# The byte comparison of a message-passing kernel: from two tensors to one tensor and a column

## The chip, the cores and the metric

The kernel runs on one core of a Trainium2 chip. The metric is the time of one execution on the device in microseconds (us). Engines are called as in the profile: PE (matrix products), PEld (its weight loads), DVE, ACT, POOL and SP; they run side by side, each through its own instructions in order, and wait for each other on semaphores.

## The reference, cut to what matters

A graph has 6250 nodes with 128 features and 206,250 directed edges, sorted by destination. Each edge carries 64 attributes.

```
h       = relu(layernorm(x))
deg     = max(number of edges into a node, 1)
weight  = (deg[src] * deg[dst]) ** -0.5
message = (h[src] + relu(attr @ W1e + b1e) @ W2e + b2e) * weight
agg     = segment_sum(message, dst)
out     = mlp((1 + eps) * h + agg) + h
y       = x + out * rsqrt(mean(out**2) + 1e-6) * rms_w
```

Everything is float32 at the kernel's edges. What the change touches is one step on the way to `deg[src] ** -0.5` of each edge.

## The kernel before, in words

The edges are cut into tiles of 128 and the tiles into 48 steps of 34. In each step 18 tiles are "dense": the rows h[src] and the degree factor of their edges are picked out by matrix products with one-hot matrices. The other 16 are "gathered": POOL issues one indirect DMA for each (L1025), 128 table rows at a time. Steps are unrolled; `one(c, u)` of each engine writes its instructions of step c, in five phases p = 0 to 4, and u = c % 2 picks the half of a double buffer.

A node number is split as 49 * low + high. `s_kp` and `s_parts` hold the degree factors as a table of 128 rows (low) by 49 columns (high). For a dense tile the factor of its 128 edges comes in three instructions:

- `turn_low` (L1234, DVE): the low parts of the edges stand as bytes, one copy in each of the 128 partitions (`low_b`). Comparing each byte with the partition's own number (`part_f`, one float32 in each partition) gives a one-hot matrix of 128 rows by 256 edges, in float16 (`low_t`). One instruction does the two tiles of a pair; a step has nine pairs, and `low_t` is a ring of four.
- `look` (L1064, PE): the one-hot matrix as weights, `s_parts` as moving data: 98 columns for each edge in PSUM.
- `pick_s` (L1264, DVE): keeps the one column that is the edge's high part, and sums it into `s_d`.

This runs one step ahead of the rest: in phase p of step c, DVE turns the pairs that PE looks up in phase p + 1 for step c + 1 (in phase 4, the first two pairs of step c + 2). `LOOKS = [0, 2, 4, 6, 8, 9]` says how many pairs a phase has: two, in the last phase one.

The rest of a phase on DVE, in the order of `one` in `pass_vector`: the one-hot codes of a pair of tiles (`pair`, L1248, two instructions, and L1245 for every third pair), `turn_low`, scalings and comparisons of the selection matrices (L1294, L1256, L1280), `pick_s`, the codes of one more pair. PE, in a phase: `edge_mlp` (L1045, L1051), `count_pair` of an odd pair (L1099), `look`, some of the 49 matrix products of `spread_rows` (L1110), `count_pair` of an even pair. `count_pair` p waits for DVE's codes of pair p and for ACT's copy (`keep_counts`, L1193) of pair p - 1. ACT alternates those copies with the relu of `edge_mlp` (L1185). The dense sums (L1077) stand in phase 4, the gathered ones (L1089) in phase 1 of the next step. POOL's gathers are held back to a fixed place in this order (two waits in `pass_gpsimd`): each waits for a `count_pair` or a `keep_counts` of the step before.

SP loads the bytes of step c (`low_src`, L996) as one row sent to all partitions, once DVE has turned the last pair of step c - 2; they are first read one step later. Before the loop, DVE makes the bytes from the source numbers (L603 to L609) in a 128 by 864 layout, and SP writes them to `low_src` in DRAM (L279) and loads two steps of them (L923).

Of the kernel before, what the change touches and what calls it, by code (L numbers as in the profile page):

```python
# [5 lines left out]
F16 = mybir.dt.float16  # L6
BF16 = mybir.dt.bfloat16
I32 = mybir.dt.int32
U8 = mybir.dt.uint8
ALU = mybir.AluOpType  # L10
# [28 lines left out]
GROUP_G = [0, 4, 8, 12]  # L39
TILES = -(-E // 128)  # L40
S = -(-TILES // (TS - 1)) - 1
SHORT = S * TS - TILES
# [31 lines left out]
ACCW = N + 2 * WIN  # L74
ROWP = -(-S * TD * 128 // 128)
MASKED = -4096.0
# [7 lines left out]
def build(nc, t):  # L84
    ctx = ExitStack()
    with ctx:
# [7 lines left out]
        s_kp = nc.dram_tensor("s_kp", (1, NBLK, NB), F32).ap()  # L94
        low_src = nc.dram_tensor("low_src", (S, TD * 128), U8).ap()

# [47 lines left out]
        outside = sb("outside", [128, 8], BF16)  # L144
        arena = sb("arena", [128, 28288])
        bank2 = [ctx.enter_context(nc.psum_tensor(f"bank{2 * i}_{2 * i + 1}", [128, 1024], F32)) for i in range(4)]
# [6 lines left out]
        def take(*dims):  # L153
            size = 1
            for d in dims:
                size *= d
            o[0] += size
            assert o[0] <= 28288, o[0]
            return arena[:, o[0] - size:o[0]]
# [63 lines left out]
        loop.scratch = strip_words[:, 0:S * TD].rearrange("p (s t) -> p s t", s=S)  # L223
        loop.low_b = take(2 * TD * 128 // 4).bitcast(U8).rearrange("p (u e) -> p u e", u=2)
        loop.low_t = take(RL * 2 * 128 // 2).bitcast(F16).rearrange("p (r t e) -> p r t e", r=RL, t=2)
        loop.code_oh = take(PB * 2 * NBLK * WS // 2).bitcast(F16).rearrange("p (u t k w) -> p u t k w", u=PB, t=2, w=WS)
# [20 lines left out]
        def begin_sync(sp):  # L247
# [30 lines left out]
            sp.wait_ge(low_src_ready, 1)  # L278
            sp.dma_start(low_src.rearrange("s e -> (s e)").rearrange("(p r) -> p r", p=128), src_row16).then_inc(low_src_out, 16)  # L279
            sp.wait_ge(s_kept, 1)  # L280
# [637 lines left out]


def load_low(sp, loop, low_src, loaded):  # L920

    for c in range(2):
        sp.dma_start(loop.low_b[:, c, :], low_src[c:c + 1, :].broadcast_to((128, TD * 128))).then_inc(loaded, 16)  # L923


def edge_pass(nc, t, loop, table, s_kp, low_src, T16, acc, rel_s, rel_d, lo_h, iota_l, hi_f, code, s_parts, off, base_f, base_i,
# [7 lines left out]
    with ExitStack() as st:  # L934
# [45 lines left out]
        def pass_sync(sp):  # L980
            def one(c, u):
                if not live(c):
                    return

                def attributes(q):
                    if c >= 2:
                        sp.wait_ge(z_ps, (c - 2) * NPH + ATTR_PHASES[q + 1])
                    pairs = slice(ATTR_PAIRS[q], ATTR_PAIRS[q + 1])
                    sp.dma_start(attr[:, u, pairs, :], t["attr"][c, :, pairs, :]).then_inc(attr_in[u][q], 16)

                if c < 2:
                    for q in range(AP):
                        attributes(q)
                    return
                sp.wait_ge(low_t_ready, (c - 1) * UL)
                sp.dma_start(low_b[:, u, :], low_src[c:c + 1, :].broadcast_to((128, TD * 128))).then_inc(low_in[u], 16)  # L996
                attributes(0)
                attributes(1)
                attributes(2)
            steps(sp, one)  # L1000

            sp.wait_ge(z_ps, S * NPH)
            sp.dma_start(loop.early_s, s_kp[:, 0:EARLY, :].broadcast_to((128, EARLY, NB))).then_inc(early_in, 16)
            sp.dma_start(loop.early_rows, table.rearrange("(p k) d -> p k d", k=NBLK)[:, 0:EARLY, :]).then_inc(early_in, 16)
            sp.wait_ge(low_t_ready, S * UL)
            load_low(sp, loop, low_src, first_in)
            sp.wait_ge(first_in, 32)
            sp.wait_ge(early_in, 32)
# [26 lines left out]
        def pass_tensor(pe):  # L1035
# [19 lines left out]
            def look(c, p):  # L1055

                first, last = LOOKS[p], LOOKS[p + 1]
                pe.wait_ge(low_t_ready, c * UL + last)
                if not (isinstance(c, int) and c * UL + first < 1):
                    pe.wait_ge(s_ready, c * UL + first)  # L1060
                for k in range(first, last):
                    for j in range(2):
                        at = (2 * (k - first) + j) * LK
                        mm = nc.tensor.matmul(look_ps[:, at:at + LK], low_t[:, (c * UL + k) % RL, j, :], s_parts[:, :],  # L1064
                                              start=True, stop=True)
                mm.then_inc(looked, 1)
# [159 lines left out]
        def pass_vector(v):  # L1226

            def turn_low(c, u, k):

                if k == 0 and c >= 2:  # L1230
                    v.wait_ge(low_in[u], (c - u) * 8)
                if c * UL + k >= RL:
                    v.wait_ge(looked, look_of(c * UL + k - RL))
                nc.vector.tensor_tensor(low_t[:, (c * UL + k) % RL, :, :].rearrange("p t e -> p (t e)"), low_b[:, u, 2 * k * 128:(2 * k + 2) * 128],  # L1234
                                        part_f[:, 0:1].broadcast_to((128, 256)), ALU.is_equal).then_inc(low_t_ready, 1)

# [215 lines left out]
```

## Time and profile before

| | us |
|---|---|
| median of 3 runs | 1422.81 |
| lowest and highest | 1418.84, 1429.44 |
| the profiled execution | 1418.27 |
| its span, first to last instruction | 1416.5 |
| what lies around the span | 1.8 |
| granted clock of PE | 0.973 of full |
| PE busy | 1108.7 |
| DVE busy | 1050.7 |
| POOL busy | 890.3 |
| ACT busy | 713.7 |

The profile's page gives busy time over the whole span. The loop over steps fills it from about 104 us to about 1350 us; in front of it stand the node statistics and the tables, behind it the node network. No engine is busy all the time: what sets the pace inside the loop has to be read from the waits and from the order of instructions.

### The profile page before, as it was taken

Reading aid. Unit: us, or ns where it says so; the run is one execution under the profiler, and the core shown is the slowest. Engines: PE = TensorE matmul, PEld = TensorE weight load, DVE = VectorE, ACT = ScalarE, POOL = GpSimd, SP = SyncE. Lnnn points to the kernel's source line nnn. Section 1 sums busy time; section 2 is a strip of 40 time slices with the busy share of each in tenths; the row PEclk is TensorE's granted clock in tenths of the full one; section 3 lists DMA queues with packets and bytes.
Section 4 is the critical chain, followed back from the end, with each engine's and each line's share of the span. In section 5 each row is a group of like instructions: output and inputs, shape, how many; then the busy total and the mean of one; then the engine's idle time right before and its main releaser. Section 6 shows DMA issues by size and latency. Waiting matters only on the chain. (4 is left out here: it accounts for less than half of the span.)

```text
span 1416.5 us, 34517 instructions
## 1 busy us (share of the span) xinstructions
PE 1108.7 (78%) x12051; PEld 834.7 (59%) x12051; DVE 1050.7 (74%) x4594; ACT 713.7 (50%) x1313; POOL 890.3 (63%) x790
## 2 busy tenths in 40 slices
PE   0517888888887888788888888887887888878886
PEld 0505666666665665566666666665665666656664
DVE  6897777677786687677777777776776877867638
ACT  7545445455454454455454454554454544544525
POOL 1155766677676676666677666675666676666535
PEclk9998999999998999999999999999999999999998
DMA  5053333333333333333333333333333333332154
GB/s 192 0 213 86 97 93 98 106 91 92 108 95 94 93 98 93 91 93 86 105 97 97 91 98 107 85 98 88 85 94 104 96 94 91 95 96 80 34 212 170
DMA packets 60617, 142.92 MB, mean 101 GB/s; under 512 B 16819, under 2 KB 24550, under 8 KB 60064
## 3 DMA queue, kind: packets, MB, share of 16 engines
q1 hardware_dynamic: 35504, 88.05, 19.5%
q0 software_dynamic: 23936, 49.45, 14.1%
q10 hardware_dynamic: 1008, 3.21, 0.6%
q8 instruction: 100, 1.64, 0.5%
q14 instruction: 69, 0.57, 0.1%
HBM read 134.06 MB, written 6.57 MB: 99 GB/s over the span
## 5 line engine op out<-in xcount | busy, mean ns | idle before, releaser
L1025 POOL DMA_INDIRECT arena<-node_rows,idx x748 | 847.2, 1133 | 414.1 <-issue 194.2
L1193 ACT ACTIVATE arena<-bank 128x686 f16<-128x686 f32 x432 | 392.8, 909 | 484.6 <-PE bank L1099 334.3
L1264 DVE SCALAR_TENSOR_TENSOR arena<-iota_h,hi_f,bank 128x98 f32<-128x98 f32 x864 | 224.2, 315 | 309.7 <-remote 211.3
L1099 PE MATMUL bank<-arena 128*128 128x343 f16 x864 | 227.5, 345 | 143.9 <-ACT arena L1193 105.6
L1110 PE MATMUL bank<-t_words,arena 128*126 128x256 f16 x2352 | 318.4, 279 | 21.9 <-issue 16.7
L1248 DVE TENSOR_SCALAR arena<-iota_c,code 128x343 f16<-128x343 f16 x864 | 304.7, 428 | 0.1
L1185 ACT ACTIVATE arena<-bank 128x512 f32<-128x512 f32 (+1 forms) x432 | 226.4, 571 | 154.3 <-PE bank L1051 104.7
L1110 PEld LDWEIGHTS bank<-t_words,arena 128*126 128x126 f16 x2352 | 260.0, 139 | 34.8 <-issue 33.5
L1051 PE MATMUL bank<-w1e,arena 64*128 64x128 f32 x3264 | 230.2, 277 | 3.1 <-issue 3.1
L1051 PEld LDWEIGHTS bank<-w1e,arena 64*128 64x128 f32 x3264 | 224.6, 194 | 8.4 <-issue 4.4
L1099 PEld LDWEIGHTS bank<-arena 128*128 128x128 f16 x864 | 80.7, 133 | 216.7 <-issue 184.5
L1234 DVE TENSOR_TENSOR arena<-arena,part_f 128x256 f16<-128x256 uint8 x432 | 163.2, 416 | 0.8 <-DVE t_words L621 0.6
L1064 PE MATMUL bank<-s_parts,arena 128*128 128x98 f16 x864 | 79.6, 211 | 38.5 <-DVE arena L1234 22.1
L1256 DVE TENSOR_TENSOR arena<-rel_s,iota_s 128x128 f32<-128x128 f32 (+1 forms) x432 | 105.6, 284 | 0.0
L1064 PEld LDWEIGHTS bank<-s_parts,arena 128*128 128x128 f16 x864 | 61.5, 99 | 73.6 <-issue 29.2
L1077 PE MATMUL bank<-arena 128*32 128x128 f32 x1728 | 86.0, 290 | 22.5 <-issue 22.5
L1089 PE MATMUL bank<-arena 128*32 128x256 f32 x1536 | 100.9, 382 | 0.8
L1045 PE MATMUL bank<-bias_split,ones_bf 64*128 64x512 bf16 (+2 forms) x480 | 87.4, 361 | 0.0
L1077 PEld LDWEIGHTS bank<-arena 128*32 128x32 f32 x1728 | 56.0, 114 | 43.9 <-issue 36.8
L1245 DVE TENSOR_TENSOR arena<-lo_h,iota_l 128x768 f16<-128x768 f16 x144 | 79.6, 553 | 2.7 <-PE bank L1099 2.7
L1264 DVE DVE_READ_ACCUMULATOR arena<-iota_h,hi_f,bank 128x1 f32 x864 | 73.7, 85 | 0.0
L1089 PEld LDWEIGHTS bank<-arena 128*32 128x32 f32 x1536 | 52.4, 109 | 32.0 <-issue 7.0
(199 smaller groups left out, 851.1 us busy)
## 6 DMA issues: line engine op xcount, KB each, us to landing
arena<-in_attr SPq DMA_DIRECT2D x48, 512.0 KB
arena<-in_attr SPq DMA_DIRECT2D x48, 448.0 KB
arena<-low_src SPq DMA_DIRECT2D x50, 288.0 KB, 8.2
arena<-node_rows,idx POOLq DMA_INDIRECT x748
arena<-in_attr SPq DMA_DIRECT2D x48, 128.0 KB
node_rows<-arena SPq DMA_DIRECT2D x1, 3160.5 KB, 8.9
arena<-in_x ACTq DMA_DIRECT2D x7, 448.0 KB, 10.7
arena<-in_x SPq DMA_DIRECT2D x6, 512.0 KB, 13.9
```

Source lines behind the costliest of these rows:

```text
L1025: nc.gpsimd.indirect_dma_start(out=edge_rows[:, u, j, 0:ROW], out_offset=None, in_=table, in_offset=bass.IndirectOffsetOnAxis(ap=idx[:, c, ...
L1051: mm = nc.tensor.matmul(z_bank[:, at:at + D], attr[rowsof, u, pair, :], w1e[rowsof, :], start=False, stop=j == len(pairs) - 1)
L1064: mm = nc.tensor.matmul(look_ps[:, at:at + LK], low_t[:, (c * UL + k) % RL, j, :], s_parts[:, :], start=True, stop=True)
L1077: mm = nc.tensor.matmul(sum_d_ps[g * GW:(g + 1) * GW, :], sel_d[:, first + g, :], r_d[:, first + g, :], start=k == 0, stop=k == UD - 1 - g ...
L1089: mm = nc.tensor.matmul(sum_g_ps[g * GW:(g + 1) * GW, :], sel_g[:, first + g, :], edge_rows[:, u, first + g, 1:XW], start=i == 0, stop=i = ...
L1099: mm = nc.tensor.matmul(pair_bank[:, j * 512:j * 512 + CW], low_oh[:, (u + 2 * p // LB) % 2, :, 2 * p % LB + j], code_oh[:, p % PB, j, :, ...
L1110: mm = nc.tensor.matmul(x_sum[0:XC, 0:2 * D], strip[:, u, k, :], T16[:, k, :], start=k == 0, stop=k == NBLK - 1)
L1185: nc.scalar.activation(out.rearrange("p (j o) d -> p o j d", o=2), z[:, :, j0:j0 + n // 2, :], ACT.Relu).then_inc(r_ready, 1)
L1193: nc.scalar.activation(strip[:, u, :, 2 * p * W:2 * p * W + 2 * W].rearrange("p k (t w) -> p t k w", t=2), pair_bank[:, :].rearrange("p (t ...
L1234: nc.vector.tensor_tensor(low_t[:, (c * UL + k) % RL, :, :].rearrange("p t e -> p (t e)"), low_b[:, u, 2 * k * 128:(2 * k + 2) * 128], par ...
L1248: ins = nc.vector.tensor_scalar(code_oh[:, p % PB, j, :, 0:W], iota_c[:, :].rearrange("p (k w) -> p k w", w=W), code[:, column(c), 2 * p + ...
L1264: ins = nc.vector.scalar_tensor_tensor(out=loop.picked[:, at:at + LK], in0=iota_h[:, :], scalar=hi_f[:, column(c), at_slot], in1=look_ps[: ...
```

## The change

The bytes of a pair of tiles are laid out anew and compared by another instruction.

- Layout: the 256 bytes of a pair are filled up with two zeros to 258 and cut into three rows of 86; each row gets one more byte behind it, so a row is 87 bytes long and a pair 261. A step has 9 * 261 = 2349 bytes in place of 2304. The host lays them out; the bytes are made in a 128 by 881 layout in place of 128 by 864, and the load of a step takes 2349 bytes to each partition.
- Instruction: `tensor_scalar` with the partition's number as a scalar operand, in place of `tensor_tensor` with that number as a second tensor, repeated. It reads three rows of 86 bytes (the 87th is skipped) and writes one run of 258 float16 to `low_t`, whose rows are 258 long; `look` reads the first and the second 128 of them.
- The arena is 32 words longer; the buffers behind `low_b` and `low_t` move up by 28 words.

Counts, order and waits of all instructions stay.

```diff
+LOW_ROWS, LOW_RUN = 3, 86
+LOW_PAIR = LOW_ROWS * (LOW_RUN + 1)
+LOW_STEP = UL * LOW_PAIR
+LOW_OUT = LOW_ROWS * LOW_RUN
-ROWP = -(-S * TD * 128 // 128)
+ROWP = -(-S * LOW_STEP // 128)
...
-        low_src = nc.dram_tensor("low_src", (S, TD * 128), U8).ap()
+        low_src = nc.dram_tensor("low_src", (128, ROWP), U8).ap()
...
-        loop.low_b = take(2 * TD * 128 // 4).bitcast(U8).rearrange("p (u e) -> p u e", u=2)
-        loop.low_t = take(RL * 2 * 128 // 2).bitcast(F16).rearrange("p (r t e) -> p r t e", r=RL, t=2)
+        loop.low_b = take(2 * -(-LOW_STEP // 4)).bitcast(U8).rearrange("p (u e) -> p u e", u=2)[:, :, 0:LOW_STEP].rearrange(
+            "p u (k a r) -> p u k a r", k=UL, a=LOW_ROWS)
+        loop.low_t = take(RL * LOW_OUT // 2).bitcast(F16).rearrange("p (r e) -> p r e", r=RL)
...
+def low_of_step(low_src, c):
+
+    run = low_src.rearrange("p r -> (p r)")[c * LOW_STEP:(c + 1) * LOW_STEP]
+    return run.unsqueeze(0).broadcast_to((128, LOW_STEP))
...
-                sp.dma_start(low_b[:, u, :], low_src[c:c + 1, :].broadcast_to((128, TD * 128))).then_inc(low_in[u], 16)
+                sp.dma_start(low_b[:, u, :, :, :].rearrange("p k a r -> p (k a r)"), low_of_step(low_src, c)).then_inc(low_in[u], 16)
...
-                        mm = nc.tensor.matmul(look_ps[:, at:at + LK], low_t[:, (c * UL + k) % RL, j, :], s_parts[:, :],
+                        mm = nc.tensor.matmul(look_ps[:, at:at + LK], low_t[:, (c * UL + k) % RL, j * 128:(j + 1) * 128], s_parts[:, :],
...
-                nc.vector.tensor_tensor(low_t[:, (c * UL + k) % RL, :, :].rearrange("p t e -> p (t e)"), low_b[:, u, 2 * k * 128:(2 * k + 2) * 128],
-                                        part_f[:, 0:1].broadcast_to((128, 256)), ALU.is_equal).then_inc(low_t_ready, 1)
+                nc.vector.tensor_scalar(low_t[:, (c * UL + k) % RL, :].rearrange("p (a r) -> p a r", a=LOW_ROWS), low_b[:, u, k, :, 0:LOW_RUN],
+                                        part_f[:, 0:1], None, ALU.is_equal).then_inc(low_t_ready, 1)
```

## Rows read from the trace of the kernel before

**Rows 1.** The page, busy us of an engine (share of the span) and its instructions.

```profile
PE 1108.7 (78%) x12051; PEld 834.7 (59%) x12051; DVE 1050.7 (74%) x4594; ACT 713.7 (50%) x1313; POOL 890.3 (63%) x790
```

**Rows 2.** Waits, all engines: who waited for whom: us in total, times, longest.

```profile
PE bank L1099 <- ACT arena L1193: 105.6, 130, 3.4
...
PE bank L1099 <- DVE arena L1248: 9.6, 26, 1.2
...
PE bank L1064 <- DVE arena L1264: 8.9, 4, 2.8
...
DVE arena L1264 <- remote: 211.3, 63, 6.7
DVE arena L1264 <- PE bank L1064: 97.9, 69, 4.5
```

**Rows 3.** One line's instructions: duration min/median/max in ns, first and last start in us.

```profile
L1234 DVE TENSOR_TENSOR arena<-arena,part_f x432: 398/416/439, 92.4 to 1319.3; 128x256 f16<-128x256 uint8 x144
...
L1248 DVE TENSOR_SCALAR arena<-iota_c,code x864: 412/428/453, 104.4 to 1342.2; 128x343 f16<-128x343 f16 x173
```

**Rows 4.** Groups of DVE instructions by line and shape: count, busy us, mean ns, idle us before.

```profile
L1256 DVE TENSOR_TENSOR arena<-rel_s,iota_s 128x128 f32<-128x128 f32 x384 | 95.1, 292 | 0.0
L1245 DVE TENSOR_TENSOR arena<-lo_h,iota_l 128x768 f16<-128x768 f16 x144 | 79.6, 553 | 2.7 <-PE bank L1099 2.7
...
L1294 DVE TENSOR_TENSOR arena<-arena 128x128 f32<-128x128 f32 x192 | 46.6, 286 | 0.0
...
L1323 DVE TENSOR_SCALAR arena<-iota,off 128x128 f32<-128x128 f32 x96 | 22.9, 282 | 0.0
...
L1342 DVE TENSOR_SCALAR rel_s<-rel_s 128x1632 f32<-128x1632 f32 x1 | 1.0, 1004 | 0.0
...
L610 DVE CAST lo_h<-code 128x864 f16<-128x864 int32 x1 | 0.9, 873 | 0.0
...
L1343 DVE TENSOR_SCALAR rel_d<-rel_d 128x864 f32<-128x864 f32 x1 | 0.6, 605 | 0.0
```

**Rows 5.** Timeline, us 845 to 855, one step: start, duration, what, [idle before <-releaser].

```profile
845.13 0.32 DVE L1264 SCALAR_TENSOR_TENSOR arena<-iota_h,hi_f,bank 128x98 f32<-128x98 f32 x1 [0.44 <-PE bank L1064]
...
847.76 0.74 DVE L1234 TENSOR_TENSOR arena<-arena,part_f 128x256 f16<-128x256 uint8 x2
...
850.92 1.33 DVE L1248 TENSOR_SCALAR arena<-iota_c,code 128x343 f16<-128x343 f16 x4
851.70 0.54 PE L1099 MATMUL bank<-arena 128*128 128x343 f16 x2 [0.33 <-DVE arena L1248]
...
852.80 1.09 ACT L1185 ACTIVATE arena<-bank 128x512 f32<-128x512 f32 x2 [1.71 <-PE bank L1051]
...
853.77 0.91 ACT L1193 ACTIVATE arena<-bank 128x686 f16<-128x686 f32 x1
...
854.83 0.51 PE L1099 MATMUL bank<-arena 128*128 128x343 f16 x2 [0.88 <-ACT arena L1193]
```

**Rows 6.** Timeline, us 97 to 103, DVE and POOL ahead of the first step.

```profile
97.01 1.16 POOL L1025 DMA_INDIRECT arena<-node_rows,idx  x1 [0.30 <-issue]
97.38 0.76 DVE L1234 TENSOR_TENSOR arena<-arena,part_f 128x256 f16<-128x256 uint8 x2
...
98.47 0.94 POOL L1025 DMA_INDIRECT arena<-node_rows,idx  x1 [0.30 <-issue]
...
101.72 0.84 DVE L907 TENSOR_SCALAR code<-code 128x864 f32<-128x864 f32 x1
```

**Rows 7.** Waits of POOL: us in total, times, longest.

```profile
POOL arena L1025 <- PE bank L1099: 118.2, 79, 4.5
POOL arena L1025 <- ACT arena L1193: 55.5, 39, 11.1
POOL arena L1025 <- remote: 38.9, 37, 1.8
```

**Rows 8.** The page, DMA issues: count, KB each, median us from issue to landing.

```profile
arena<-low_src SPq DMA_DIRECT2D x50, 288.0 KB, 8.2
```

More of the change, by code:

```diff
@@ L40 @@
 TILES = -(-E // 128)
+LOW_ROWS, LOW_RUN = 3, 86
+LOW_PAIR = LOW_ROWS * (LOW_RUN + 1)
+LOW_STEP = UL * LOW_PAIR
+LOW_OUT = LOW_ROWS * LOW_RUN
+assert 256 <= LOW_OUT
 S = -(-TILES // (TS - 1)) - 1
@@ L144, in build @@
         outside = sb("outside", [128, 8], BF16)
-        arena = sb("arena", [128, 28288])
+        arena = sb("arena", [128, 28320])
         bank2 = [ctx.enter_context(nc.psum_tensor(f"bank{2 * i}_{2 * i + 1}", [128, 1024], F32)) for i in range(4)]
@@ L157, in take @@
             o[0] += size
-            assert o[0] <= 28288, o[0]
+            assert o[0] <= 28320, o[0]
             return arena[:, o[0] - size:o[0]]
@@ L278, in begin_sync @@
             sp.wait_ge(low_src_ready, 1)
-            sp.dma_start(low_src.rearrange("s e -> (s e)").rearrange("(p r) -> p r", p=128), src_row16).then_inc(low_src_out, 16)
+            sp.dma_start(low_src, src_row16).then_inc(low_src_out, 16)
             sp.wait_ge(s_kept, 1)
@@ L917, in load_numbers @@
     sp.dma_start(loop.idx.rearrange("p s t -> p (s t)"), t["src_g"]).then_inc(loaded, 16)
+def low_of_step(low_src, c):
+    run = low_src.rearrange("p r -> (p r)")[c * LOW_STEP:(c + 1) * LOW_STEP]
+    return run.unsqueeze(0).broadcast_to((128, LOW_STEP))
 def load_low(sp, loop, low_src, loaded):
     for c in range(2):
-        sp.dma_start(loop.low_b[:, c, :], low_src[c:c + 1, :].broadcast_to((128, TD * 128))).then_inc(loaded, 16)
+        sp.dma_start(loop.low_b[:, c, :, :, :].rearrange("p k a r -> p (k a r)"), low_of_step(low_src, c)).then_inc(loaded, 16)
 def edge_pass(nc, t, loop, table, s_kp, low_src, T16, acc, rel_s, rel_d, lo_h, iota_l, hi_f, code, s_parts, off, base_f, base_i,
@@ L1431 @@
     laid["src_d"] = dense.transpose(2, 0, 1).reshape(128, S * TD)
-    laid["src_row"] = dense.reshape(128, ROWP)
+    of_pairs = _np.pad(dense.reshape(S, UL, 256), ((0, 0), (0, 0), (0, LOW_OUT - 256))).reshape(S, UL, LOW_ROWS, LOW_RUN)
+    of_pairs = _np.pad(of_pairs, ((0, 0), (0, 0), (0, 0), (0, 1))).reshape(S * LOW_STEP)
+    laid["src_row"] = _np.pad(of_pairs, (0, 128 * ROWP - S * LOW_STEP)).reshape(128, ROWP)
     laid["src_g"] = src[tile_of_slot[:, TD:]].transpose(2, 0, 1).reshape(128, S * TG)
```

## The prediction

> **What bounds the kernel now.** I read the busy times first, then the waits, then one step of the timeline. PE is busy for 1108.7 of 1416.5 us and DVE for 1050.7, so neither is full on the average [rows 1]. The waits say which of them is late for the other [rows 2]: DVE's `pick_s` stands still for 211.3 + 97.9 = 309.2 us until PE has looked the pairs up, which is 6.4 us in each of 48 steps. PE waits for DVE's codes for 9.6 us, for `pick_s` for 8.9, and for ACT's copy of the counts for 105.6. So inside the loop PE's ordered work and its exchange with ACT set the pace, and DVE comes after. A step takes (1319.3 - 92.4) / 48 = 25.6 us [rows 3].
>
> DVE has one place in a step where it is late. In the shown step it waits 0.44 us in phase 1 (845.13) and then works without a pause through two comparisons (847.76) to the codes of pair 7, the first two of the four instructions at 850.92. PE waits 0.33 us for these at 851.70 and 0.88 us for ACT at the next `count_pair`, 854.83 [rows 5]. All of PE's waits of the first kind are 26, of 9.6 us [rows 2]. The second wait takes up what the first one loses: it ends with ACT's copy from 853.77, which comes behind the relu from 852.80, and that one waited for `edge_mlp`, not for pair 7 [rows 5].
>
> **The change part by part.** *The comparison.* 432 instructions of 416 ns [rows 3] go and 432 others come, of a shape that the trace does not have. Its price has four parts, from rows of its kind.
> - A `tensor_scalar` on float32 costs 1004 ns for 1632 elements and 605 for 864 [rows 4]: 399 / 768 = 0.52 ns an element and 605 - 449 = 156 fixed.
> - With one scalar for each partition, 128 elements cost 282 [rows 4] in place of 156 + 67 = 223, so such a scalar is 59 more.
> - Bytes do not run at the pace of float16 in a `tensor_tensor`: 128 float32 elements cost 292 and 768 float16 553 [rows 4], 0.41 ns an element more; from those 128 to the 256 bytes at 416 [rows 3] it is 124 / 128 = 0.97.
> - So the new instruction is between 156 + 59 + 258 * 0.52 = 349 ns and 156 + 59 + 258 * 1.04 = 483. The codes' `tensor_scalar`, whose rows are uneven like these (343 elements in, 49 rows of 7 out), gives a higher end: if its 428 [rows 3] hold 0.52 ns an element, it has 250 fixed, and 250 + 268 = 518.
>
> Which pace? One-source instructions on 4-byte elements at 0.52 ns are held when POOL issues gathers: L907 took 840 and L610 873, where the same 864 elements cost 605 elsewhere [rows 4, 6]. The codes run beside those gathers 864 times and stay between 412 and 453 [rows 3], so their pace is of another kind, the float16 one. Bytes have no such pace, and their rows split unevenly as the codes' do (three rows in, one run of 258 out). I take 483 ns: 67 more than now, the slower instruction. The range keeps 349 (66 less) and 518 (102 more).
>
> Over the run that is 432 * 67 = 28.9 us of DVE time, 0.60 a step. *Its cover* is DVE's own waiting of 6.4 us a step [rows 2]. Behind the long wait of phase 4 come four comparisons up to the wait of phase 1: 0.27 later, and the shown wait of 0.44 takes that. From there to pair 7 come two: PE's 0.33 becomes 0.46, and PE's next 0.88 shrinks by as much [rows 5]. The three others end in the wait of phase 4. If that cover is gone (a step without the wait for ACT), PE loses 2 * 67 ns; in all 26 places that is 3.5 us, in none 0. I take 1.0, nearer to none, since the row of the next wait is the larger one.
>
> *Ahead of the loop* the comparisons stand in line with `look` and `pick_s` and nothing hides them: the row at 97.38 is one of six such (five of two, one of one, 92.4 to 105 us) [rows 6]; 11 * 67 ns = 0.7 us. Making the bytes for 881 columns in place of 864 is four instructions of 17 * 0.52 = 9 ns more: 0.04.
>
> *The loads.* 50 loads of 288 KB land after 8.2 us in the median [rows 8]; 2% more bytes make it 8.4, an estimate from that row. They are issued a step of 25.6 us ahead of their first reader. Rows that start at odd addresses are not in the trace: bounds 0 and twice the time, 16.4, still hidden; I take 0. What SP queues behind them, the attributes, keeps its place. *The ring and the buffers behind it* move by 112 bytes; instructions that read them stay the same, 0 taken, and nothing in the trace prices it.
>
> *POOL.* A gather beside two old comparisons took 1.16 us, the next one, with none beside it, 0.94 [rows 6]. The new instruction has one tensor less to read, so these 0.22 may go: 216 pairs, 47.5 us of POOL's time at most. None of it is on the path: `scale_gathered` (L1294), which waits for gathers, has 0.0 us idle in front of it [rows 4], and POOL itself waits 118.2 + 55.5 + 38.9 = 212.6 us for its places in the order of PE and ACT [rows 7]. I take 0.
>
> **The sum.** 1418.3 for the profiled execution, + 1.0 in the loop + 0.7 ahead of it = 1420.0 us. The median of the runs is 4.5 above that execution, so the forecast for a median is 1424.5 us: no change.
>
> **The rivals.** *DVE becomes the bound* (slower). Place: the run from phase 4's wait to pair 7. It decides once four comparisons use up the wait of phase 1, 0.44 / 4 = 110 ns each, and two more the wait for ACT, 0.88. At 518 ns the first is nearly so. Then all of 28.9 us shows: 1447 for the profiled execution, 1452 as a median; at 518 ns 44 us, 1467. For it: in that run DVE has hardly a gap, and PE does wait at its end. Against it: 309 us of waiting elsewhere, and PE's next wait, which is ACT's. Chance 0.14.
>
> *The instruction runs at 0.52 ns* (faster). 349 ns; pair 7 comes 0.13 earlier, 26 * 0.13 = 3.4 us, and 0.7 ahead of the loop: 1414 for the profiled execution, 1419 as a median; if every comparison showed, 28.5 us, 1394. Against it: held ones, at + 235 ns (L907), would eat the gain at one in four. The Trainium skill ("VectorE: DVE Perf Modes", "Mode 2×_2P — use both read ports for one tensor") gives `tensor_scalar` two elements a cycle from SBUF, but only where the outermost counts of source and destination are both even or equal; by the first half of it the price is 349, by the second, 3 against 258, it is the slow one. The codes' row agrees with the second half as far as it goes. Chance 0.14, of it 0.03 for over 1%.
>
> *POOL's freed time counts* (faster). Up to 47.5 us, 1371 and 1375; already a third of it would be more than 1%. The Trainium skill ("SBUF — State Buffer", "Who interferes with whom") says that a DVE instruction with two SBUF inputs gets in the way of GpSimd's reads, and one with a single input outside the two-port modes does not; the 1.16 against 0.94 agrees. Against it: the idle 0.0 in front of L1294 and POOL's own waits. Chance 0.05.
>
> *The instruction costs what the old one did*, because the fixed part and the scalar weigh less than rows of other shapes say: 1418 and 1423. Chance 0.05.
>
> **How the numbers follow.** 0.62 is left for the forecast. About 1%, 14 us, is what a measurement of this kernel tells from no change; three runs of it lay 10.6 us apart. Faster by that: 0.05 for POOL, 0.03 for the fast pace, 0.02 for spread: 0.10. Slower: 0.13 of the 0.14, and 0.02 for odd addresses and moved buffers: 0.15. Within: 0.75. The range goes from 1409, under the fast pace's median with the spread of the runs, to 1440, 11 us of the slow rival's 28.9 included; what lies outside is 0.07 below and 0.12 above.
>
> **What would show it.** In the changed kernel's groups, the comparison at about 483 ns with little spread (349 and a spread of 200 means the fast pace, held by POOL). DVE busy up by about 29 us, DVE's waits for `look` down by about as much. PE's waits for the codes up from 9.6 by 3 us, those for ACT down. POOL's gathers shorter in the mean and its waits longer. The forecast is wrong if PE's waits for DVE grow by 10 us or more, or if the gathers' consumer turns out to wait.

## The result, and the profile after

The changed kernel takes 1442.5 us in the median of ten runs (1439.0 to 1446.7), the kernel before 1423.1 (1417.9 to 1444.0): 19.4 us more, a ratio of 1.0137 with an interval of 1.0115 to 1.016. It is slower, and it lies 2.5 us above the end of the range. The profiled execution took 1443.19 us, 24.9 more than that of before, with a span of 1441.5. Lines from the loop on are numbered 12 higher than before (L1234 is L1246, L1264 is L1276, L1099 is L1111, L1193 is L1205, L1025 is L1037).

The page of the changed kernel, busy us of each engine, beside [rows 1]:

```profile
PE 1125.2 (78%) x12051; PEld 840.1 (58%) x12051; DVE 1071.6 (74%) x4594; ACT 714.8 (50%) x1313; POOL 805.8 (56%) x790
```

DVE has 20.9 us more, where about 29 were forecast; POOL has 84.5 less. The comparison by itself, its durations in ns as min/median/max, is the row that answers to the first of [rows 3]:

```profile
L1246 DVE TENSOR_SCALAR arena<-arena,part_f x432: 455/473/502, 92.5 to 1343.3; 128x258 f16<-128x258 uint8 x144
```

473 ns, with little spread, where 483 were forecast: the price came near. The two groups of instructions that changed, count, then busy us and mean ns, then the idle time ahead:

```profile
L1037 POOL DMA_INDIRECT arena<-node_rows,idx x748 | 762.7, 1020 | 523.3 <-issue 183.3
...
L1246 DVE TENSOR_SCALAR arena<-arena,part_f 128x258 f16<-128x258 uint8 x432 | 187.3, 473 | 0.8 <-DVE t_words L627 0.6
```

A gather takes 1020 ns in the mean, before 1133. Now the waits, beside [rows 2] and [rows 7], in us, times and the longest:

```profile
DVE arena L1276 <- remote: 217.0, 76, 5.1
...
POOL arena L1037 <- PE bank L1111: 149.9, 123, 4.2
...
PE bank L1111 <- ACT arena L1205: 131.7, 134, 2.7
POOL arena L1037 <- ACT arena L1205: 125.7, 52, 11.1
...
DVE arena L1276 <- PE bank L1076: 95.5, 67, 4.8
...
POOL arena L1037 <- remote: 59.8, 49, 1.7
...
PE bank L1111 <- DVE arena L1260: 9.9, 30, 0.6
...
PE bank L1076 <- DVE arena L1276: 9.2, 4, 2.9
```

DVE's waits for `look` are 217.0 + 95.5 = 312.5 us, before 309.2: the comparisons took 20.9 us more and none of it came out of these waits. PE waits for DVE's codes for 9.9 us (9.6) and for `pick_s` for 9.2 (8.9): DVE is not late for it. What has grown is PE's wait for ACT's copy, from 105.6 to 131.7. And POOL waits 149.9 + 125.7 + 59.8 = 335.4 us for its places, before 212.6.

Where in a step the time goes shows on the timeline at `count_pair` 3 and the `look` behind it in phase 1. Start and duration in us, first before, in the step whose later part is [rows 5]:

```profile
842.91 1.97 POOL L1025 DMA_INDIRECT arena<-node_rows,idx  x1 [0.30 <-issue]
842.91 0.75 DVE L1234 TENSOR_TENSOR arena<-arena,part_f 128x256 f16<-128x256 uint8 x2
...
844.38 0.54 PE L1099 MATMUL bank<-arena 128*128 128x343 f16 x2
...
844.95 0.90 ACT L1193 ACTIVATE arena<-bank 128x686 f16<-128x686 f32 x1 [0.36 <-PE bank L1099]
...
845.18 0.94 POOL L1025 DMA_INDIRECT arena<-node_rows,idx  x1 [0.30 <-issue]
...
846.00 0.51 PE L1099 MATMUL bank<-arena 128*128 128x343 f16 x2 [0.68 <-ACT arena L1193]
```

and after, in a step of the same kind:

```profile
882.44 0.86 DVE L1246 TENSOR_SCALAR arena<-arena,part_f 128x258 f16<-128x258 uint8 x2
882.45 0.94 POOL L1037 DMA_INDIRECT arena<-node_rows,idx  x1 [0.30 <-issue]
...
883.69 0.95 POOL L1037 DMA_INDIRECT arena<-node_rows,idx  x1 [0.30 <-issue]
...
883.92 0.54 PE L1111 MATMUL bank<-arena 128*128 128x343 f16 x2
...
884.59 0.40 PE L1122 MATMUL bank<-t_words,arena 128*126 128x256 f16 x2
...
885.52 0.90 ACT L1205 ACTIVATE arena<-bank 128x686 f16<-128x686 f32 x1 [1.39 <-PE bank L1111]
885.58 0.32 DVE L1276 SCALAR_TENSOR_TENSOR arena<-iota_h,hi_f,bank 128x98 f32<-128x98 f32 x1 [1.27 <-PE bank L1076]
...
886.57 0.51 PE L1111 MATMUL bank<-arena 128*128 128x343 f16 x2 [1.59 <-ACT arena L1205]
```

Before, the matmuls of `count_pair` 3 end at 844.38 + 0.54 = 844.92 and ACT's copy starts at 844.95. After, they end at 884.46, and ACT, which has nothing else to do, starts at 885.52, 1.06 us later; DVE's `pick_s`, which waits for the `look` right behind, starts at 885.58. PE itself goes on meanwhile: the first two matmuls of `spread_rows` start at 884.59. From `count_pair` 3 to the next one it was 1.62 us and is 2.65. Two things differ on POOL. The gather that starts with the two comparisons took 1.97 us beside `tensor_tensor` and 0.94 beside `tensor_scalar`. So the gather behind it starts at 883.69, 0.77 us ahead of the end of `count_pair` 3, where it started 0.26 us after that end before.

Ends that are seen late can be counted in the whole trace, as the time between the modelled end of the last matmul of a `count_pair`, `look` or `edge_mlp` and the event of its semaphore (the profile works out PE's ends; where nothing is late, the event comes 0.01 to 0.03 us behind). In the steps 3 to 45, `count_pair` 3 is over 0.6 us late in 41 of 43 steps after, in 2 of 42 before. The place of the gather goes with it: in 39 of the 43 steps after, the last gather ahead of this end starts 0.5 to 1.0 us before it, and in all 39 the end is late; before, that is so in one step, which is not late. Over all three kinds, 466 of 863 ends were over 0.3 us late already in the kernel before, 536 of 869 are now.

PE's granted clock does not give the difference. The lower of its two levels (a granted share of 0.5, 1.2 GHz) was granted for 75.9 us of the profiled execution before and for 90.6 us after. PE can have lost half of the 14.7 us more at the most, 7 us, an estimate from these stretches; and e5 below, which is faster than both, has 104.2 us of it.

### The profile page after: what moved, and what is told of

Read it like the earlier page. It is cut to its first block and busy times, and to the rows that moved or that the text cites. A ratio compares the mean times of both kernels' runs of the same rounds, so it can differ in the third digit from the quotient of the medians.

```text
span 1441.5 us, 34517 instructions
## 1 busy us (share of the span) xinstructions
PE 1125.2 (78%) x12051; PEld 840.1 (58%) x12051; DVE 1071.6 (74%) x4594; ACT 714.8 (50%) x1313; POOL 805.8 (56%) x790
## 3 DMA queue, kind: packets, MB, share of 16 engines
q0 software_dynamic: 23936, 49.45, 13.7%
## 5 line engine op out<-in xcount | busy, mean ns | idle before, releaser
L1037 POOL DMA_INDIRECT arena<-node_rows,idx x748 | 762.7, 1020 | 523.3 <-issue 183.3
L1205 ACT ACTIVATE arena<-bank 128x686 f16<-128x686 f32 x432 | 393.1, 910 | 486.7 <-PE bank L1111 316.9
L1276 DVE SCALAR_TENSOR_TENSOR arena<-iota_h,hi_f,bank 128x98 f32<-128x98 f32 x864 | 224.3, 316 | 312.6 <-remote 217.0
L1111 PE MATMUL bank<-arena 128*128 128x343 f16 x864 | 229.3, 348 | 163.2 <-ACT arena L1205 131.7
L1122 PE MATMUL bank<-t_words,arena 128*126 128x256 f16 x2352 | 325.5, 282 | 10.1 <-issue 4.0
L1122 PEld LDWEIGHTS bank<-t_words,arena 128*126 128x126 f16 x2352 | 264.2, 141 | 26.6 <-issue 22.5
L1111 PEld LDWEIGHTS bank<-arena 128*128 128x128 f16 x864 | 81.3, 134 | 238.9 <-issue 213.3
L1246 DVE TENSOR_SCALAR arena<-arena,part_f 128x258 f16<-128x258 uint8 x432 | 187.3, 473 | 0.8 <-DVE t_words L627 0.6
L1076 PE MATMUL bank<-s_parts,arena 128*128 128x98 f16 x864 | 84.2, 214 | 33.2 <-DVE arena L1246 22.2
L1089 PEld LDWEIGHTS bank<-arena 128*32 128x32 f32 x1728 | 56.3, 111 | 58.6 <-issue 49.8
L1276 DVE DVE_READ_ACCUMULATOR arena<-iota_h,hi_f,bank 128x1 f32 x864 | 74.2, 86 | 0.0
L1101 PEld LDWEIGHTS bank<-arena 128*32 128x32 f32 x1536 | 49.0, 109 | 40.3 <-issue 12.7
```

What stands on the lines that cost most here:

```text
L1037: nc.gpsimd.indirect_dma_start(out=edge_rows[:, u, j, 0:ROW], out_offset=None, in_=table, in_offset=bass.IndirectOffsetOnAxis(ap=idx[:, c, ...
L1089: mm = nc.tensor.matmul(sum_d_ps[g * GW:(g + 1) * GW, :], sel_d[:, first + g, :], r_d[:, first + g, :], start=k == 0, stop=k == UD - 1 - g ...
L1101: mm = nc.tensor.matmul(sum_g_ps[g * GW:(g + 1) * GW, :], sel_g[:, first + g, :], edge_rows[:, u, first + g, 1:XW], start=i == 0, stop=i = ...
L1111: mm = nc.tensor.matmul(pair_bank[:, j * 512:j * 512 + CW], low_oh[:, (u + 2 * p // LB) % 2, :, 2 * p % LB + j], code_oh[:, p % PB, j, :, ...
L1122: mm = nc.tensor.matmul(x_sum[0:XC, 0:2 * D], strip[:, u, k, :], T16[:, k, :], start=k == 0, stop=k == NBLK - 1)
L1205: nc.scalar.activation(strip[:, u, :, 2 * p * W:2 * p * W + 2 * W].rearrange("p k (t w) -> p t k w", t=2), pair_bank[:, :].rearrange("p (t ...
```

## The experiments

The theories: **D**, DVE's longer comparison or the new instruction itself makes the kernel slower; **L**, the layout does (uneven rows, loads, the moved buffers); **P**, the shorter gathers move POOL's next gathers to a place where they hold back PE's ends. Gathers of a step are numbered 0 to 15; an even one waits for a `keep_counts`, an odd one for a `count_pair` (`pass_gpsimd`). The one that starts with the two comparisons is 13, the next 14. The last column counts the steps 3 to 45 in which the end of `count_pair` 3 is over 0.6 us late.

| run | median us | ratio to before | interval | gather, mean ns | `count_pair` 3 late |
|---|---|---|---|---|---|
| the change | 1442.5 | 1.0137 | 1.0115 to 1.016 | 1020 | 41 of 43 |
| e1 rows of 87, two tensors | 1423.3 | 1.0017 | 0.9977 to 1.0057 | 1139 | 8 of 43 |
| e2 before, buffers moved | 1421.3 | 0.9978 | 0.9943 to 1.0013 | 1142 | 2 of 42 |
| e3 before, 60 ns more of DVE | 1482.2 | 1.0411 | 1.0391 to 1.0431 | 998 | 39 of 43 |
| e4 three rows of 68 | 1461.7 | 1.0276 | 1.0254 to 1.0297 | 1029 | 36 of 43 |
| e5 the change, gather 14 moved | 1414.2 | 0.9937 | 0.99 to 0.9973 | 1026 | 0 of 43 |
| e6 as e3, gather 14 moved | 1442.2 | 1.0104 | 1.0038 to 1.017 | 966 | 0 of 43 |
| e7 before, 4 gathers | 1175.3 | 0.8237 | 0.8186 to 0.8287 | 1035 | 0 of 43 |
| e8 the change, 4 gathers | 1179.7 | 0.8268 | 0.8217 to 0.8319 | 951 | 0 of 43 |
| e9 comparisons 4, 5 changed | 1497.0 | 1.0532 | 1.0428 to 1.0636 | 1104 | 31 of 43 |
| e10 all but 4, 5 changed | 1423.6 | 1.0022 | 0.9974 to 1.007 | 1062 | 16 of 41 |
| e11 the change, 6 and 14 moved | 1390.5 | 0.9803 | 0.9693 to 0.9913 | 1003 | 0 of 43 |
| e12 the change, 9 and 14 moved | 1463.1 | 1.0293 | 1.0191 to 1.0394 | 1033 | 33 of 43 |
| e13 4 gathers, 12 memsets | 1205.6 | 0.8509 | 0.8447 to 0.8572 | 1039 | 0 of 43 |
| e14 4 gathers, 12 plain copies | 1174.6 | 0.8293 | 0.8232 to 0.8354 | 1097 | 0 of 43 |
| e15 before, 6 and 14 moved | 1403.6 | 0.9879 | 0.9836 to 0.9921 | 1136 | 0 of 41 |
| e16 the change, 6, 7, 14 moved | 1465.2 | 1.0358 | 1.0276 to 1.044 | 1016 | 1 of 43 |
| e17 8 gathers, every second | 1175.6 | 0.8069 | 0.801 to 0.8129 | 1045 | 0 of 43 |
| e18 8 gathers, in pairs | 1186.6 | 0.8147 | 0.8086 to 0.8207 | 1156 | 0 of 43 |

The kernel before took 1423.0 to 1424.5 us beside the runs e1 to e16, and 1456.9 beside e17 and e18, which are therefore set beside each other and not beside the rest by their ratios.

**e1, the new rows with the old instruction.**

```
-nc.vector.tensor_scalar(low_t..., low_b[:, u, k, :, 0:LOW_RUN], part_f[:, 0:1], None, ALU.is_equal)
+nc.vector.tensor_tensor(low_t..., low_b[:, u, k, :, 0:LOW_RUN],
+    part_f[:, 0:1].unsqueeze(1).broadcast_to((128, LOW_ROWS, LOW_RUN)), ALU.is_equal)
```

> New layout of the bytes, moved buffers and the longer loads, but compared by the two-tensor instruction, about 418 ns for 258 elements. Theory D (the comparison's 57 ns more are what DVE passes on): as the kernel before, 1423 us, within 5. Theory L (the layout: moved buffers or odd rows slow PE or the loads): as the changed kernel, 1442. Theory P (POOL's gathers, now shorter, move traffic to a worse moment): POOL busy goes back to about 890 us and the time to 1423.

**e2, the old kernel with the moved buffers**: 28 words taken ahead of `code_oh`.

```
+take(28)
 loop.code_oh = take(PB * 2 * NBLK * WS // 2)...
```

> The kernel before with nothing changed but that the buffers behind low_t stand 28 words later, as in the changed kernel. Theory D: 1423 us. Theory L, if it is the moved buffers: 1442. Theory P: 1423.

Neither differs from the kernel before. L is out: rows at odd addresses, 2% more bytes and moved buffers cost nothing that shows. In e1 the gathers last as before too, in the page's group (count, busy us, mean ns, idle ahead):

```profile
L1037 POOL DMA_INDIRECT arena<-node_rows,idx x748 | 852.2, 1139 | 420.0 <-issue 193.5
```

**e3, more DVE time in the old kernel**: a memset of four words, 62 ns, behind each comparison, each to another place of a ring.

```
 nc.vector.tensor_tensor(low_t..., ALU.is_equal).then_inc(low_t_ready, 1)
+nc.vector.memset(loop.idle[:, 4 * idle_at:4 * idle_at + 4], 0.0)
```

> The kernel before with one tiny instruction on DVE behind each comparison (a memset of 4 words that nobody reads, estimated at 60 ns from the MEMSET rows): 432 * 60 ns = 26 us of DVE time, while layout, loads and POOL's gathers stay as before. Theory D: slower by 18 to 26 us, 1441 to 1449. Theories L and P: 1423.

**e4, the new instruction at the old duration**: three rows of 68 in place of 86; the rest of `low_t` is zeroed once, ahead of the loop.

```
-low_t[..., :]..., low_b[:, u, k, :, 0:LOW_RUN]
+low_t[..., 0:3 * 68]..., low_b[:, u, k, :, 0:68]
```

> The changed kernel with three rows of 68 compared in place of 86 (a fifth of the pair's edges is left out, so its sums are not the reference's): about 473 - 54 = 419 ns, with the one-tensor instruction, the new layout and the short gathers. Theory D: 1423 us. Theories L and P: 1442.

e3 became 58.7 us slower with 432 * 62 ns = 26.8 us of work added (8.7 us more in DVE's busy time), and e4, with DVE's time back at 1051.1 us (411 ns a comparison), is 19 us slower than the change, not back at 1423. No price of DVE's time gives both. What the two have in common with the change is short gathers and a late `count_pair` 3. In e3 gathers are short although `tensor_tensor` stayed: in the steps looked at, gather 13 starts 0.04 to 0.05 us ahead of the comparison there (2.02 and 1.98 to 1.97 us before the end of `count_pair` 3) and takes 0.95, where before the two start together and it takes 1.97. The kernel before shows the same by itself: the 30 gathers that start within 0.005 us of a comparison took 1.97 us in the median, the 19 that start 0.04 us ahead of one 0.94. The gathers' group on the page of e3:

```profile
L1026 POOL DMA_INDIRECT arena<-node_rows,idx x748 | 746.2, 998 | 581.9 <-issue 170.7
```

So DVE's time alone does not give the loss. The new instruction itself could still do it, and P is put to the test.

**e5, one gather moved in the changed kernel. e6, the same in e3's kernel.**

```
+if j == 14:
+    pool.wait_ge(pair_ps, (c - 1) * NA + 13)
-if j % 2:
+elif j % 2:
     pool.wait_ge(pair_ps, (c - 1) * NA + (j // 2 + 6))
```

> The changed kernel, with one gather of the sixteen in a step moved: number 14 waits for `count_pair` 3 of its step, as number 15 does, in place of ACT's copy behind `count_pair` 2. The comparison stays as the change made it. Theory P (a gather that POOL issues less than about 1.8 us ahead of the end of a matmul group holds that group's semaphore back; the shorter gathers of the changed kernel moved number 14 from after `count_pair` 3 to 0.6 to 0.8 us ahead of it): `count_pair` 3 is seen on time again, the interval from it to `count_pair` 4 falls from 2.6 us to 1.6, the time falls to 1420 to 1428 with DVE still at about 1071 us busy. Theory D (it is DVE's time or the new instruction itself that makes the kernel slower): no change, 1438 to 1447.

> The kernel before with the 60 ns instruction behind each comparison (1482 us), and gather number 14 moved behind `count_pair` 3 as in the run ahead of this one. Theory P: `count_pair` 3 is on time, up to 1.03 us a step comes back, 48 * 1.03 = 49 us; other places of that kernel show late ends too (`count_pair` 2 and 7), which stay: 1433 to 1465. Theory D: no change, 1476 to 1488.

e5 gains 28.3 us on the change, more than the change had lost, below what P expected, with the new comparison everywhere and DVE at 1072.5 us; e6 gains 40.0, within what P expected. The timeline of e5 at the place:

```profile
897.20 0.94 POOL L1039 DMA_INDIRECT arena<-node_rows,idx  x1 [0.30 <-issue]
...
898.55 0.54 PE L1113 MATMUL bank<-arena 128*128 128x343 f16 x2
...
899.13 0.90 ACT L1207 ACTIVATE arena<-bank 128x686 f16<-128x686 f32 x1 [0.27 <-PE bank L1113]
...
899.36 0.94 POOL L1039 DMA_INDIRECT arena<-node_rows,idx  x1 [1.22 <-PE bank L1113]
...
900.17 0.51 PE L1113 MATMUL bank<-arena 128*128 128x343 f16 x2 [0.68 <-ACT arena L1207]
```

Gather 13 is as short as in the changed kernel, 14 waits for `count_pair` 3 and starts at 899.36. ACT starts at 899.13, 0.04 us after the matmuls end, and the next `count_pair` comes 1.62 us after this one, as before the change.

**e9 and e10, the change at two of nine comparisons, and at the other seven.** Numbers 4 and 5 are those beside which gather 13 starts.

```
+if k not in (4, 5):      # e10: if k in (4, 5)
+    nc.vector.tensor_tensor(low_t..., ALU.is_equal)
+else:
     nc.vector.tensor_scalar(low_t..., part_f[:, 0:1], None, ALU.is_equal)
```

> The change's rows of 87 with `tensor_tensor` for seven of the nine comparisons of a step, and `tensor_scalar` for numbers 4 and 5 alone: the two beside which gather 13 starts. Theory P: gather 13 alone becomes short, 14 starts 0.6 to 0.8 us ahead of the end of `count_pair` 3 and holds it back, and nearly the whole loss is there with two ninths of the change: 1434 to 1446. Theory D: the loss goes with the number of comparisons changed, 2/9 of 19 us: 1425 to 1430.

> The complement: `tensor_scalar` for seven of nine comparisons, `tensor_tensor` for numbers 4 and 5. Theory P: gather 13 is stretched as before, 14 falls behind `count_pair` 3, and the loss is gone but for other places where gathers moved: 1420 to 1430. Theory D: 7/9 of 19 us stay: 1435 to 1441.

e9, timeline at `count_pair` 3:

```profile
951.37 0.94 POOL L1037 DMA_INDIRECT arena<-node_rows,idx  x1 [0.30 <-issue]
951.38 0.85 DVE L1250 TENSOR_SCALAR arena<-arena,part_f 128x258 f16<-128x258 uint8 x2
...
952.62 0.95 POOL L1037 DMA_INDIRECT arena<-node_rows,idx  x1 [0.30 <-issue]
...
952.63 0.54 PE L1111 MATMUL bank<-arena 128*128 128x343 f16 x2
...
954.45 0.90 ACT L1205 ACTIVATE arena<-bank 128x686 f16<-128x686 f32 x1 [2.16 <-PE bank L1111]
...
955.49 0.51 PE L1111 MATMUL bank<-arena 128*128 128x343 f16 x2 [1.76 <-ACT arena L1205]
```

and e10:

```profile
634.65 1.98 POOL L1037 DMA_INDIRECT arena<-node_rows,idx  x1 [0.30 <-issue]
634.65 0.75 DVE L1247 TENSOR_TENSOR arena<-arena,part_f 128x258 f16<-128x258 uint8 x2
...
636.11 0.54 PE L1111 MATMUL bank<-arena 128*128 128x343 f16 x2
...
636.69 0.90 ACT L1205 ACTIVATE arena<-bank 128x686 f16<-128x686 f32 x1 [0.32 <-PE bank L1111]
...
636.93 0.94 POOL L1037 DMA_INDIRECT arena<-node_rows,idx  x1 [0.30 <-issue]
```

With only two comparisons of nine changed, gather 13 takes 0.94 us, 14 starts 0.55 ahead of the end of `count_pair` 3 (952.63 + 0.54 = 953.17), and ACT starts 1.28 us late. With the other seven changed and these two as before, gather 13 takes 1.98, 14 starts after the end, and ACT is on time in the shown step; the time is that of the kernel before. Within e10 the steps differ among themselves: in the 11 in which the last gather ahead of the end of `count_pair` 3 starts 0.5 to 1.0 us before it, that end is late in all 11; in the 21 in which it starts more than 1.3 us before, in none. That decides between D and P: the effect goes with these two instructions and what they do to one gather, not with the number of comparisons changed. But e9 lost 72.6 us, far more than the 10 to 22 that P allowed. Its step is 27.8 us where the change has 26.6, and ends are late at other places too. Which arrangement of sixteen gathers costs how much, P does not tell.

**e7 and e8, four gathers of sixteen in a step**, before and changed.

```
-return [j for j in range(first, first + n) if ...]
+return [j for j in range(first, first + 1) if ...]
```

> The kernel before with 4 gathers of the 16 in a step (the first of each unit); the other twelve tiles' rows are not fetched. Theory P: fewer semaphores are held back, so it is faster than the kernel before, 1370 to 1412. Theory D: POOL was off the path, so 1418 to 1426.

> The changed kernel with the same 4 gathers of 16 in a step. Theory P: without the gathers that hit `count_pair` 3 the change costs what DVE's own part of it costs, so it lies within 6 us of the kernel before with 4 gathers. Theory D: the difference of 19 us stays, 15 to 23 us above it.

This went far past what P expected: without twelve of the gathers the kernel takes 249.2 us less (1424.5 to 1175.3). Late ends are 46 of 912, and all 46 are the `look` of phase 4, one in a step, 0.65 us late in the mean. Waits of e7 that answer to [rows 2]:

```profile
DVE arena L1264 <- PE bank L1064: 75.0, 95, 1.7
...
PE bank L1099 <- ACT arena L1193: 42.8, 90, 1.2
```

DVE's waits for `look` have gone from 309.2 to 75.0 us and PE's for ACT from 105.6 to 42.8. Some of the 249.2 us can be the clock's: its lower level was granted for 14.8 us in place of 75.9, which is worth half of the difference, 31 us, at the most (an estimate as above). With so few gathers the change costs 1179.65 - 1175.32 = 4.3 us, inside the 6 that P allowed.

**e13 and e14, what in a gather does it.** In e7's kernel the twelve gathers of a step that are left out get a memset of 900 words on POOL in their place, or a plain copy of 128 neighbouring rows.

```
 if j == UNITS_G[i][0]:
     nc.gpsimd.indirect_dma_start(...)
 else:
-    nc.gpsimd.indirect_dma_start(...)
+    nc.gpsimd.memset(loop.idle, 0.0)                                                       # e13
+    nc.gpsimd.dma_start(out=edge_rows[:, u, j, 0:ROW], in_=table[j * 128:(j + 1) * 128, :])  # e14
```

> The kernel before with 4 gathers of 16 in a step, and in the place of each of the other twelve (same waits ahead of it) a memset on POOL of 900 words, which lasts about as long as a gather's instruction (0.94 us at a rate of 5.65 us for 6506 words, 0.8 us or more); the twelve tiles' rows are not fetched. If POOL's being busy, or its place in the order, holds PE's ends: 1400 to 1425, the time of the kernel before. If it is what a gather does apart from that (its descriptors, its transfer): the time with 4 gathers and nothing else, 1172 to 1185.

> The kernel before with twelve of the sixteen gathers of a step replaced by plain copies of 128 neighbouring rows of the same table to the same tile, issued by POOL at the same places (other rows are fetched than the reference wants; the bytes are the same). If it is the transfer of 128 rows of 516 bytes that holds PE's ends: 1400 to 1425. If it is the making of descriptors for a list of indices: 1175 to 1220, as with 4 gathers.

e14 is at 1174.6, no more than with the copies left out. Its groups on POOL, count, busy us and mean ns, idle ahead:

```profile
L1030 POOL DMA_DIRECT2D arena<-node_rows x556 | 302.7, 546 | 257.3 <-PE bank L1102 183.2 <-ACT arena L1196 50.4 <-issue 23.5
L1026 POOL DMA_INDIRECT arena<-node_rows,idx x192 | 210.5, 1097 | 247.2 <-ACT arena L1196 227.6 <-issue 15.0 <-ACT arena L325 4.6
```

and its software queue on the page, packets, MB, share:

```profile
q0 software_dynamic: 23936, 49.45, 16.5%
```

It is the same queue with the same 23,936 packets and 49.45 MB as in the changed kernel, so neither the bytes nor the number of packets hold anything. The memsets, 854 ns each and each waiting for the one before, cost 30 us and not 249, 20 us above the upper end of the expectation; they made no more ends late (46 of 910), so that cost is of another kind, and was not followed up. What is left is the issue of a gather by a list of indices, or that its rows lie scattered where the copies' rows are neighbours. No run gathers neighbouring rows by a list, but the trace of e7 speaks for the issue: the `look` that is held there is seen 1.47 to 1.53 us after the start of the gather ahead of it, and in 39 of 43 steps no packet of POOL's queue moves between these two moments.

**e17 and e18, apart or behind each other.** Eight gathers and eight plain copies in a step, in turn or two and two.

```
-if j == UNITS_G[i][0]:
+if j % 2 == 0:        # e18: if j % 4 < 2
     nc.gpsimd.indirect_dma_start(...)
```

> The kernel before with 8 of the 16 gathers of a step kept, every second one, and plain copies of 128 neighbouring rows in the place of the others (other rows are fetched there than the reference wants). If each gather holds PE's ends by itself: (8 - 4) / 12 of the 249 us between 4 gathers and 16, so 1258. If it takes two gathers close behind each other: near the time with 4, 1174 to 1195.

> The same number of gathers and plain copies, but two gathers behind each other and then two copies. If each gather holds PE's ends by itself: 1258 again. If it takes two close behind each other: clearly above the run with every second one, 1210 to 1300.

e17's groups on POOL, count, busy us and mean ns, idle ahead:

```profile
L1026 POOL DMA_INDIRECT arena<-node_rows,idx x384 | 401.4, 1045 | 280.0 <-ACT arena L1196 236.8 <-issue 37.0 <-ACT arena L325 4.7
L1030 POOL DMA_DIRECT2D arena<-node_rows x364 | 213.3, 586 | 126.0 <-PE bank L1102 119.5 <-issue 0.3
```

and e18's:

```profile
L1026 POOL DMA_INDIRECT arena<-node_rows,idx x384 | 443.8, 1156 | 343.1 <-ACT arena L1196 192.0 <-issue 77.8 <-PE bank L1102 68.3
L1030 POOL DMA_DIRECT2D arena<-node_rows x364 | 212.0, 588 | 32.7 <-PE bank L1102 22.0 <-issue 3.7 <-ACT arena L1196 1.2
```

In turn, eight gathers take 1175.6 us, as four did on another chip (1175.3); in pairs 11.0 us more, less than the 1210 of the expectation, with 136 late ends of 802 in place of 47 of 824. A gather by itself can hold an end (the `look` of phase 4 is all of the late ends in e7 and 42 of 47 in e17), but four more of them cost nothing that shows in the time; gathers close behind each other do, and eight in pairs are still far from sixteen in long rows.

A reading that fits the numbers, and no more than that: in e17, of the 87 ends in the steps 3 to 45 that fall 0.8 to 1.2 us after the start of a gather, 39 are held, until 1.5 us after that start in the mean; 37 of these are the `look` of phase 4, and what spares the others is not known. Behind each other, gathers start 883.69 - 882.45 = 1.24 us apart, sooner than the first one lets go, so a held end can be passed on to the next; with a plain copy between them they are 1.83 us or more apart. In the shown steps of after and e9, ACT starts 885.52 - 883.69 = 1.83 and 954.45 - 952.62 = 1.83 us after the start of gather 14.

**e11, e12, e15 and e16, better places.** One or two gathers more are moved, in the changed kernel or in the one before.

```
 if j == 14:
     pool.wait_ge(pair_ps, (c - 1) * NA + 13)
+elif j == 6:                                    # e11, e15, e16
+    pool.wait_ge(pair_ps, (c - 1) * NA + 9)
+elif j == 9 and c < S - 1:                      # e12
+    pool.wait_ge(looked, (c + 1) * NPH + 1)
+elif j == 7:                                    # e16
+    pool.wait_ge(looked, c * NPH + NPH)
```

> The changed kernel with gather 14 behind `count_pair` 3 (1414 us by itself), and gather 6 moved as well, from ACT's copy behind `count_pair` 7 to behind `count_pair` 8, which it held back by 2.5 us in the mean. Theory P: `count_pair` 8 ends on time, what follows (`look` of phase 4) is held by gather 7 or 8 instead: between 1370 and 1414. Theory D has nothing to say on it: 1438 to 1447.

> The changed kernel with gather 14 behind `count_pair` 3, and gather 9 moved from `count_pair` 0 to behind the `look` of phase 0, so that it and 10 no longer stand ahead of `count_pair` 1 and that `look` (held back by 0.8 to 1.2 us). Theory P: 0 to 1 us a step more, 1370 to 1414, unless the later gathers, in a denser row, hold `count_pair` 2 instead (then up to 1430). Theory D: 1438 to 1447.

> The kernel before, `tensor_tensor` everywhere, with the two gathers moved as in the run of 1390.5 us (6 behind `count_pair` 8, 14 behind `count_pair` 3). Theory P: gather 14 stands there already in most steps, so only number 6 gains: 1380 to 1412, within 1% of the changed kernel with the same moves.

> The changed kernel with gathers 6 and 14 moved (1390.5 us), and gather 7 moved behind the `look` of phase 4, which 6, 7 and 8 in one row hold back by 3.5 us in the shown step. Theory P: that `look` ends on time, 7 and 8 may hold `count_pair` 0 instead: 1350 to 1392.

e11 beats both kernels: 1390.5 us, 0.9803 of before (0.9693 to 0.9913). The same moves without the change give 1403.6, 0.9879 (0.9836 to 0.9921), on another chip; the two intervals overlap, so with gathers placed better the change is worth nothing that can be told, neither way. e12 and e16 lost where a gain was expected. In e12 `count_pair` 1 and the one after it are on time, but `count_pair` 3 is late again, in 33 of 43 steps; in e16 `count_pair` 1 is 2.8 us late in the mean. A gather moved out of one end's way stands in the way of another.

## Why the prediction was wrong, step by step

- *The price of the comparison.* Near: 473 ns for 483, at the slow pace, so the rival of 349 ns is out. e4 gives a second size: (473 - 411) / (258 - 204) = 1.15 ns for each byte, where 1.04 was taken, with some 177 ns fixed, where 156 + 59 = 215 were taken. So part of the near hit is luck: the pace was 28 ns too low over 258 bytes and the fixed part 38 too high. By the half of the rule of the Trainium skill ("VectorE: DVE Perf Modes", "Mode 2×_2P — use both read ports for one tensor") that asks for outermost counts both even or equal, it had to be the slow one; with 3 against 258 these rows agree, though no run tells the counts from the bytes.
- *The cover on DVE.* What it was needed for holds: PE's waits for DVE's codes grew by 0.3 us in all, forecast 3. The sign that was named for it, DVE's waits going down by what the comparisons took, did not come (312.5 for 309.2), because the step itself got longer, from 26.10 us to 26.59 (the forecast's 25.6 divides by 48 steps, though 11 of the 432 comparisons lie ahead of the loop; nothing in its sum hangs on that). The rival of DVE as the bound came nearest in size and was wrong in its mechanism: 20.5 us of DVE's time put back (e4) brought nothing back.
- *Loop 1.0 and ahead of the loop 0.7.* Where gathers are few, the change costs 4.3 us (e8 less e7), for 1.7.
- *Loads and moved buffers, 0.* Right by e1 and e2; the loads land after 5.9 us in place of 8.2, where 8.4 was forecast (7.9 in e10, with the same loads).
- *POOL: "None of it is on the path ... I take 0".* This is the step that failed, and with it the sum. That the gathers get shorter was seen, and its bound of 47.5 us was too low: the 0.22 of [rows 6] stands for a stretched gather of 1.16 us, while in the loop there are some of 1.97, and POOL lost 890.3 - 805.8 = 84.5 us [rows 1]. By the Trainium skill ("SBUF — State Buffer", "Who interferes with whom") a DVE instruction with one input in SBUF leaves GpSimd alone outside the two-port modes, and one with two gets in the way of its reads. The trace agrees: 0.94 beside the new comparisons, 1.97 beside the old where the two start together. But the forecast then asked only who waits for the gathers, found no one (the idle 0.0 of L1294), and took an earlier gather for a gain or for nothing. What a gather does to others when it is issued was not asked, so neither of the two signs of being wrong that the forecast named came: PE's waits for DVE grew by 0.6 us, and the gathers' consumer still has no idle time in front of it. Twelve of the sixteen cost this kernel 249 us (e7), and it shows in the waits of [rows 2] that were read as PE's own pace and its exchange with ACT: in such rows an end that is seen late looks the same as an engine that is late.
- *The rival "POOL's freed time counts"* had the right engine and only one sign. Its other side, freed time that puts the next gather in a worse place, is what happened.

What stays open: what in the issue of a gather holds PE's ends back, and which of them; whether the matmuls themselves end later than the profile works out or only their semaphores come late; why e9's arrangement costs 72.6 us; and the net of the 19.4 us, which `count_pair` 3 does not give alone. In the mean it became 1.01 - 0.08 = 0.93 us later, `count_pair` 8 0.83 later (1.22 to 2.05), while `count_pair` 5 and 6 came 1.04 earlier together (0.38 and 0.71 to 0.01 and 0.04), and a step grew from 26.10 to 26.59 us. That the place of gather 14 decides is shown by e5, e9 and e10; that it is the whole of it is not. The kernel before with gather 14 alone moved was not run, so how much of e5's 28.3 us that kernel would gain too is not known.

## What to carry to other kernels

An engine for which no one waits can still set the time, by what it does to others while it issues: look for ends that are seen late, that is for a consumer that starts well after its producer's last instruction while it has nothing else to do, and see what else was issued just then. Rows of gathers close behind each other are worth breaking up, and worth placing by hand, each place with a run of its own, as two of the places tried here lost (e12, e16): the sign of a small change may be only that of where it shifts them. Before a change is called slower for its own cost, undo it at the one place where its neighbour moved (e10), and move the neighbour by itself (e5).

## What the runs showed of the hardware

- Gathers in rows hold back the ends of PE's groups: 466 of 863 were over 0.3 us late in the kernel before, 46 of 912 with four gathers a step, and the kernel took 1175.3 us in place of 1424.5.
- A gather by itself can hold one: with four gathers a step the `look` of phase 4 was 0.65 us late in each of 43 steps and was seen 1.5 us after the gather's start, in 39 of them before any packet of POOL's queue moved.
- An indirect gather that starts together with two comparisons by `tensor_tensor` took 1.97 us in the median (30 of them), one that starts 0.04 us ahead of them or beside `tensor_scalar` 0.94 to 0.95.
- Plain copies issued by POOL on the same queue, with as many packets and bytes, added no late ends that tell: 49 of 869, of them 46 the same `look` of phase 4. They took POOL 546 to 588 ns each in the mean, a gather 951 to 1156.
- The pace of the byte comparison with one scalar in each partition is 1.15 ns for each byte, between 204 and 258 bytes in three rows.
